# Token choice of a mixture of experts on eight cores: a first weight block multiplied with all rows, and other orders and layouts around it

### What is the reference?

```python
x = x + tanh(g_xattn[0]) * L0_xattn(layernorm(x), ctx)
x = x + tanh(g_ffn[0])   * L0_ffn(layernorm(x))           # ternary weights
x = x + tanh(g_xattn[1]) * L1_xattn(layernorm(x), ctx)    # softmax with a temperature per head
x = x + tanh(g_ffn[1])   * L1_ffn(layernorm(x))           # below: 8 experts, D = 512, I = 2048

def L1_ffn(x, gate_w, w_gate, w_up, w_down):
    k = S // E * 2                                        # 24 of 100 tokens per expert
    affinity = softmax(x @ gate_w.T).transpose            # experts x tokens
    gating, idx = top_k(affinity, k)                      # each expert chooses tokens
    x_in = x[idx]
    h = silu(x_in @ w_gate.T) * (x_in @ w_up.T)
    return scatter_add(gating * (h @ w_down.T), idx)
```

### What was edited?

In the trunk, the values of the second attention are stored by groups of heads, so that the first three groups lie where one ring slot comes. Two pieces are issued after fewer attention rounds. The gate weights are centred (the mean over the 512 inputs taken off), by one matmul and two VectorE operations. In the mixture stage, the residual itself is transposed, without the norm: the logits need only the factor `rstd`, which the exponential applies as its scale. The first gate piece is multiplied with all 100 turned rows and a row of ones, in two parts between the steps of the choice. Its 24 rows are chosen afterwards by a matmul with `choice_of_first`, which holds the norm and the one-hot columns of the first expert. The other products keep their form. The gather is split, first expert first. The rest of it, the choice for the first gate block and the first turning come behind the second up product.

```diff
@@ trunk, sync
         expert_pieces(19, 20, own_slots=False, one_by_one=True)
+        sp.wait_ge(T1.turned_mm, (DC - 1) * ROUNDS)
+        expert_pieces(20, 21, own_slots=False)
+        sp.wait_ge(T1.values_mm, (DC - 1) * ROUNDS)
+        expert_pieces(21, 22, own_slots=False)
         sp.wait_ge(T1.turned_mm, DC * ROUNDS)
         S.load_expert_piece(sp, ONCE[0])
-        expert_pieces(20, 21, own_slots=False)
         sp.wait_ge(T1.pv_mm, DC * ROUNDS)
         S.load_expert_piece(sp, ONCE[1])
-        expert_pieces(21, 22, own_slots=False)
@@ trunk, tensor
+        pe.wait_ge(S.gw_in, 16)
+        nc.tensor.matmul(gate_sums[:, 0:DC * NE], S.ones[:], S.gwT[:].rearrange("p c e -> p (c e)"), start=True, stop=True)
         T1.transpose_tops(tops1)
@@ trunk, vector
+        link(nc.vector.tensor_reduce(S.ffn_small[:, 0:NE], gate_sums[:, 0:DC * NE].rearrange("p (c e) -> p e c", c=DC), axis=AX, op=ALU.add))
+        nc.vector.scalar_tensor_tensor(out=S.gwT[:], in0=S.ffn_small[:, 0:NE].unsqueeze(1).broadcast_to([P, DC, NE]), scalar=-1.0 / D, in1=S.gwT[:],
+                                       op0=ALU.mult, op1=ALU.add)
@@ mixture, tensor
-        keep_busy(nc, S, rb, 10)
-        pe.wait_ge(xs_ready, 1)
+        keep_busy(nc, S, rb, 5)
+        pe.wait_ge(S.x_ready, 1)
         for c in range(DC):
-            last = nc.tensor.transpose(rb[:, c * NQ:(c + 1) * NQ], xs[0:NQ, c * P:(c + 1) * P], S.ident[0:NQ, 0:NQ])
+            last = nc.tensor.transpose(rb[:, c * NQ:(c + 1) * NQ], S.X[0:NQ, c * P:(c + 1) * P], S.ident[0:NQ, 0:NQ])
...
-        keep_busy(nc, S, ob, 4)
+        def first_gate(chunks):
+            for c in chunks:
+                last = nc.tensor.matmul(gu[0:ROWS, 0, :], xT[:, c, :], S.expert_place(0)[:, c * BANK:(c + 1) * BANK], start=(c == 0), stop=(c == DC - 1))
+            return last
+        pe.wait_ge(*S.expert_piece_in(0))
+        pe.wait_ge(pool_own, 7)
+        first_gate(range(2))
         pe.wait_ge(aff_ready, 1)
         nc.tensor.transpose(rb[0:NE, 0:NQ], aff[0:NQ, :], S.ident[0:NQ, 0:NQ]).then_inc(small_turned, 1)
-        keep_busy(nc, S, ob, 9)
+        first_gate(range(2, DC)).then_inc(w_used, 1)
         pe.wait_ge(mask_ready, 1)
...
+        def gather(chunks, experts, place):
+            for c in chunks:
+                last = nc.tensor.matmul(place(c), xs[0:NQ, c * P:(c + 1) * P], hot[0:NQ, experts].rearrange("q e s -> q (e s)"), start=True, stop=True)
+            last.then_inc(gather_mm, 1)
         pe.wait_ge(hot_ready, 1)
-        for c in range(DC):
-            last = nc.tensor.matmul(gu[:, c // 2, (c % 2) * NE * CAP:(c % 2 + 1) * NE * CAP], xs[0:NQ, c * P:(c + 1) * P],
-                                    hot[0:NQ].rearrange("q e s -> q (e s)"), start=True, stop=True)
+        gather(range(DC), FIRST, lambda c: yb[:, NE + c * CAP:NE + (c + 1) * CAP])
+        pe.wait_ge(hot_ready, 2)
+        gather(range(2), OTHERS, lambda c: fb[:, 0, c * REST:(c + 1) * REST])
...
-        pe.wait_ge(xe_low, 1)
-        pe.wait_ge(xe_up, 1)
+        pe.wait_ge(xe_first, 1)
         for n, (matrix, p) in enumerate(ORDER):
...
-            else:
+            elif n > 0:
                 gate_or_up(n)
+                if (matrix, p) == ("up", 1):
+                    gather(range(2, DC), OTHERS, lambda c: fb[:, 1, (c - 2) * REST:(c - 1) * REST])
+                    pe.wait_ge(pool_own, 9)
+                    nc.tensor.matmul(rb[0:ROWS, 0:CAP], of_norm[0:NQ, :], hot[0:NQ, 0, :], start=True, stop=True).then_inc(gather_mm, 1)
+                    turn(0)
...
-                if matrix == "gate" and p >= 1:
-                    if p == 1:
-                        pe.wait_ge(pool_own, 6)
+                if matrix == "gate" and p >= 2:
                     turn(p - 1)
@@ mixture, turn(0), gate part
+                    for t in range(4):
+                        nc.tensor.matmul(fb[:, 0, t * CAP:(t + 1) * CAP], early_rows[:, t * P:(t + 1) * P], choice_of_first, start=True, stop=True)
@@ mixture, scalar
-        act.wait_ge(xT_mm, 1)
-        nc.scalar.copy(xT, rb[:, 0:DC * NQ].rearrange("p (c q) -> p c q", c=DC)).then_inc(xT_ready, 1)
-        nc.scalar.activation(exps[0:NQ, :], yb[0:NQ, 0:NE], ACT.Exp, bias=neg_top[0:NQ, :], accum_out=total[0:NQ, :])
+        nc.scalar.activation(exps[0:NQ, :], yb[0:NQ, 0:NE], ACT.Exp, bias=neg_top[0:NQ, :], scale=norm.rstd, accum_out=total[0:NQ, :])
+        act.wait_ge(w_used, 1)
+        act.wait_ge(rank_mm, 1)
+        nc.scalar.copy(early_rows, gu[0:ROWS, 0, :]).then_inc(early_out, 1)
@@ mixture, vector
         norm.statistics(link)
-        norm.normalise(dve, link, xs[0:NQ, :]).then_inc(xs_ready, 1)
+        dve.wait_ge(xT_mm, 1)
+        nc.vector.tensor_copy(xT[:, :, 0:NQ], rb[:, 0:DC * NQ].rearrange("p (c q) -> p c q", c=DC)).then_inc(xT_ready, 1)
+        norm.invert(dve, link)
...
+        link(norm.scaled(xs[0:NQ, :]))
         dve.wait_ge(exp_done, 1)
...
-        link(nc.vector.tensor_copy(work, rb[0:NE, 0:NQ]))
-            link(nc.vector.max(best[:, 8 * k:8 * k + 8], work))
+            link(nc.vector.max(best[:, 8 * k:8 * k + 8], of_tokens))
```

More of the change, by code:

```diff
@@ L162, in deviation, with invert, normalise, scaled @@
         self.nc.scalar.activation(self.std, self.std, ACT.Sqrt).then_inc(self.std_ready, 1)
-    def normalise(self, dve, link, out):
+    def invert(self, dve, link):
         dve.wait_ge(self.std_ready, self.turn + 1)
         link(self.nc.vector.reciprocal(self.rstd, self.std))
+    def normalise(self, dve, link, out):
+        self.invert(dve, link)
+        return self.scaled(out)
+    def scaled(self, out):
         return self.nc.vector.tensor_scalar(out, self.X[0:NQ, :], self.mean_var[:, 0:1], self.rstd, ALU.subtract, ALU.mult)
@@ L281, in weigh_values @@
             for g in range(HPC):
-                h = c * HPC + g
-                last = nc.tensor.matmul(self.value_banks[c % L][g * DH:(g + 1) * DH, 0:NQ], self.V[0:SIZES[j], j, h * DH:(h + 1) * DH], S.ET[0:SIZES[j], n % 2, g, t, :],
+                last = nc.tensor.matmul(self.value_banks[c % L][g * DH:(g + 1) * DH, 0:NQ], self.V[0:SIZES[j], j, c, g * DH:(g + 1) * DH], S.ET[0:SIZES[j], n % 2, g, t, :],
                                         start=(j == 0), stop=(j == KC - 1), skip_group_check=True)
@@ L1142, in vector @@
         dve.wait_ge(Q.bias_added, 2)
-        residual(T1.y_bank, S.tanh_g[0:NQ, 1:2])
+        nc.vector.scalar_tensor_tensor(out=S.X[0:NQ, :], in0=T1.y_bank[0:NQ, :], scalar=S.tanh_g[0:NQ, 1:2], in1=S.X[0:NQ, :],
+                                       op0=ALU.mult, op1=ALU.add).then_inc(S.x_ready, 1)
+        dve.wait_ge(S.x_ready, 1)
     return Programs(sync, gpsimd, tensor, scalar, vector)
@@ L1151, in mixture_stage @@
     HT, SCATTER_AT = 2 * DOWN_LAG, 3
+    FIRST, OTHERS, REST = slice(0, 1), slice(1, NE), (NE - 1) * CAP
     parts = S.once[0].rearrange("p (n b) -> p n b", n=4)
@@ L1159, in mixture_stage @@
     scatter = S.scatter[:].rearrange("p (e q) -> p e q", e=NE)
-    xT = S.scatter[:, 0:DC * NQ].rearrange("p (c q) -> p c q", c=DC)
-    upto, work, maskT = S.scatter[:, 4 * NQ:5 * NQ], S.scatter[0:NE, 5 * NQ:6 * NQ], S.scatter[0:NE, 6 * NQ:7 * NQ]
-    gwT, gw_in = S.gwT, S.gw_in
+    hot = S.late_end("hot", [P, NE, CAP])
+    ROWS = NQ + 1
+    xT = S.scatter[:, 0:DC * ROWS].rearrange("p (c q) -> p c q", c=DC)
+    upto, work, maskT = (S.scatter[0:rows, DC * ROWS + k * NQ:DC * ROWS + (k + 1) * NQ] for k, rows in enumerate((P, NE, NE)))
+    early_rows = S.scatter[0:ROWS, NE * NQ - BANK:NE * NQ]
+    of_norm = S.late_end("of_norm", [P, ROWS])
+    gwT = S.gwT
     exps, neg_top, total, aff = sb("exps", [P, NE]), sb("neg_top", [P, 1]), sb("total", [P, 1]), sb("aff", [P, NE])
-    best = sb("best", [NE, CAP])
+    top_or_choice = sb("top_or_choice", [P, CAP])
+    best, choice_of_first = top_or_choice[0:NE, :], top_or_choice[0:ROWS, :]
     mask, rank, slot = sb("mask", [P, NE]), sb("rank", [P, NE]), sb("slot", [P, CAP])
-    hot = S.late_end("hot", [P, NE, CAP])
     both = sb("both", [P, ST])
@@ L1210, in gpsimd @@
             nc.gpsimd.tensor_tensor(both[:], both[:], S.ident[:, k * ST:(k + 1) * ST], ALU.add).then_inc(pool_own, 1)
-        pool.wait_ge(gather_mm, 2)
+        nc.gpsimd.memset(xT[:, :, NQ:ROWS], 1.0).then_inc(pool_own, 1)
+        pool.wait_ge(top_ready, 1)
+        nc.gpsimd.tensor_scalar(of_norm[0:NQ, 0:NQ], S.ident[0:NQ, 0:NQ], norm.rstd, None, ALU.mult).then_inc(pool_own, 1)
+        nc.gpsimd.tensor_scalar(of_norm[0:NQ, NQ:ROWS], norm.mean_var[:, 0:1], norm.rstd, -1.0, ALU.mult, ALU.mult).then_inc(pool_own, 1)
+        pool.wait_ge(gather_mm, 3)
         nc.gpsimd.memset(hT[:, :, :, CAP:ST], 0.0).then_inc(zeros_done, 1)
@@ L1226, in tensor @@
         pe.wait_ge(xT_ready, 1)
-        pe.wait_ge(gw_in, 16)
         for c in range(DC):
-            last = nc.tensor.matmul(yb[0:NQ, 0:NE], xT[:, c, :], gwT[:, c, :], start=(c == 0), stop=(c == DC - 1))
```

(70 more changed lines are left out.)

30 lines of the change are left out of this document (14 added, 16 removed).

### Where does the old version spend its time?

One profiled execution on the slowest core, in us unless ns is written; L12 is line 12 of the kernel. 1 busy time (PEld: TensorE's weight loads), 2 busy tenths in 40 slices (PEclk: granted clock), 3 DMA queues, 4 the chain that ended last, 5 costly groups with the idle time before them and its releaser, 6 DMA issues.

```text
span 433.9 us, 7231 instructions; the slowest of 8 cores (430.4 to 433.9 us)
## 1 busy us (share of the span) xinstructions
PE 333.0 (77%) x3039; PEld 177.2 (41%) x3039; DVE 190.1 (44%) x337; ACT 134.5 (31%) x219; POOL 24.8 (6%) x45
## 2 busy tenths in 40 slices
PE   1999989979986997988999567557467465756554
PEld 1997658856655656655433111111111111111121
DVE  2545889886768964644644222111121111121221
ACT  4456766983854873441111010000000000000000
POOL 2000003730000000010000000000000000000000
PEclk9989999999999566998999856656865966585586
DMA  7998346564999985379999999999999999999992
GB/s 187 274 345 315 125 174 220 175 216 193 310 282 350 321 324 161 134 247 334 291 316 338 342 332 350 344 341 347 319 338 343 338 350 341 338 347 328 341 351 72
DMA packets 20474, 124.66 MB, mean 287 GB/s; under 512 B 3110, under 2 KB 4470, under 8 KB 5850
## 3 DMA queue, kind: packets, MB, share of 16 engines
q1 hardware_dynamic: 20442, 124.20, 85.0%
HBM read 123.99 MB, written 0.20 MB: 286 GB/s over the span
## 4 chain that ended last, share of the span: by engine, by line
DMA 49%; PE 37%; DVE 7%; ACT 4%; issue 2%; SPq 0%; DVEq 0%
DMA ring<-in_moe_down 23%; DMA ring<-in_moe_up 15%; DMA ring<-in_moe_gate 8%; PE all_big L567 7%; PE all_big L591 4%; PE all_big L1260 4%; PE all_big L716 3%; PE all_big L261 2%; PE all_big L561 2%; PE all_big L332 2%; PE all_big L143 2%; PE all_big L283 2%; DMA ring<-in_ctx 2%; ACT work L270 1%; DMA ring<-in_ffn 1%
## 5 line engine op out<-in xcount | busy, mean ns | idle before, releaser
L1260 PE MATMUL all_big<-ring,xe 128*32 128x512 f32 x496 | 87.3, 784 | 37.8 <-DMA ring<-in_moe_gate 23.5
L1435 DVE STREAM_TRANSPOSE once<-all_big 128x512 f32<-128x512 f32 x32 | 22.9, 716 | 116.5 <-PE all_big L1260 116.5
L1373 ACT ACTIVATE sg<-all_big 128x96 f32<-128x96 f32 x32 | 8.0, 250 | 173.9 <-PE all_big L1283 173.9
L1260 PE MATMUL all_big<-ring,xs 128*32 128x512 f32 x224 | 38.1, 756 | 29.0 <-DMA ring<-in_moe_down 29.0
L1260 PEld LDWEIGHTS all_big<-ring,xe 128*32 128x32 f32 x496 | 13.7, 124 | 75.0 <-issue 56.4
L1441 DVE STREAM_TRANSPOSE once<-all_big 128x512 f32<-128x512 f32 x32 | 22.9, 716 | 46.7 <-PE all_big L1260 46.7
L567 PE MATMUL all_big<-w,ctxT 128*128 128x512 f32 (+1 forms) x132 | 35.1, 413 | 0.1
L1283 PEld LDWEIGHTS all_big<-once,both 128*32 128x32 f32 x512 | 18.3, 139 | 29.3 <-issue 28.0
L1260 PEld LDWEIGHTS all_big<-ring,xs 128*32 128x32 f32 x224 | 6.3, 119 | 58.4 <-issue 38.3
L567 PEld LDWEIGHTS all_big<-w,ctxT 128*128 128x128 f32 (+1 forms) x132 | 24.1, 188 | 9.2 <-issue 3.7
L591 PE MATMUL all_big<-ctxT,w 128*128 128x362 f32 x96 | 19.5, 376 | 9.0 <-ACT ctxT L761 9.0
(11 more groups left out here) (217 smaller groups left out, 428.1 us busy)
## 6 DMA issues: line engine op xcount, KB each, us to landing
ring<-in_moe_gate SPq DMA_DIRECT2D x31, 1024.0 KB, 32.3
ring<-in_moe_up SPq DMA_DIRECT2D x31, 1024.0 KB, 32.7
ring<-in_moe_down SPq DMA_DIRECT2D x31, 1024.0 KB, 32.7
ring<-in_ffn SPq DMA_DIRECT2D x12, 1024.0 KB, 7.7
ring<-in_kv SPq DMA_DIRECT2D x3, 1024.0 KB, 13.5
ring<-in_wq SPq DMA_DIRECT2D x2, 1024.0 KB, 10.9
ring<-in_wo SPq DMA_DIRECT2D x2, 1024.0 KB, 12.4
ring<-in_ctx SPq DMA_DIRECT2D x4, 361.0 KB, 7.7
```

The lines of the kernel that those rows point to most:

```text
L1260: last = nc.tensor.matmul(bank[t * ST:(t + 1) * ST, :], operand(t), w[:, t * BANK:(t + 1) * BANK], start=start, stop=stop)
L1435: nc.vector.transpose(parts[:, 2 * (p % 2), :], gu[:, 2 * p % 3, :]).then_inc(gate_out, 1)
```

### What were the times without the change?

| what | value |
|---|---|
| median of 3 runs | 434.76 us (433.06 to 438.38) |
| profiled execution, own time | 435.6 us |
| profiled execution, span of the slowest core | 433.9 us |
| spans of the eight cores | 430.4 to 433.9 us |
| mean granted TensorE clock of the cores | 0.802 to 0.824 |
| PE, DVE, ACT, POOL busy | 77%, 44%, 31%, 6% of the span |
| HBM read | 123.99 MB |
| chain that ended last, by engine | DMA 49%, PE 37%, DVE 7%, ACT 4% |

### What did the forecast say?

DMA transfers were taken to set the end. Of a 6.4 us hole filled by early loads, about 3.3 us remain after two dry spells, with trunk work below half a microsecond: 431.4 us, between 428.8 and 435.0.

### Did it help?

The edit saved 0.64% of the run time.

The changed kernel took 431.82 us (median of 20 runs, 430.01 to 434.02) against 434.68 us before (20 runs, 432.69 to 438.38): ratio 0.9936, 95% interval 0.9918 to 0.9954, so 2.8 us faster (2.0 to 3.6). The prediction was 431.4 us. In each of the two later comparisons one run of the kernel before stood far above the others (451.92 and 443.69 us); the ratios leave it out. A ratio is not the quotient of the two medians printed beside it, and differs from it by up to 0.001.

What follows compares the result with a forecast made beforehand.

Steps and rivals of the forecast that it cites:

- The transfers set the end, and a shorter choice counts only where a slot is reloaded earlier.: From about 220 us on: DMA engines fully busy at 339 GB/s; the change brings only as much as it advances that stream.
- The two early loads fill the hole of 6.4 us; that is the ceiling, and part is lost again.: Stream at 180 to 190 us: 4.9 and 1.5 us lost, nearly all filled by loads issued two attention rounds earlier.
- The first gate product frees one slot during the choice.: In the choice of tokens: the first gate product frees one weight slot for reloading; no size of its own given.
- The reload of the second slot comes about 4 us earlier, the third only 0.8.: After the choice: reloads were at 207.74 and 208.60 us; the third waits behind about 3 us of gather and turning.
- The stream runs dry twice for 1 to 2 us; 3.3 of 6.4 us remain.: Weight stream around the slot reloads, at 3.1 us per megabyte: two dry spells leave about 3.3 us of gain.
- The half microsecond at most: In the trunk: the new work added there costs below half a microsecond.
- The rival, 437 us,: First gate block at half clock, or transpose and turning caught behind it: gate 2's reload after 211 us; no separate chance.

### Why was the prediction right, and where its sum was off?

**The main cause.** The end is set by the stream of expert weights, and the stream by the moment at which the slots of used weights can be loaded again. The change fills a hole in that stream at the end of the trunk, and keeps part of it because slots come free sooner. It brought the reload of the second used slot (that of up 1) from 18.2 to 14.9 us after the end of the trunk in the slowest core, because the choice of tokens and the way to the first products became shorter. The end of the trunk is counted from the issue of the load that waits for the attention's last output product. With all of the change in place and 16 filler matmuls added ahead of the product of up 0, that reload and the later ones came 3.6 us later and the kernel took 435.46 us against 434.94 before, ratio 1.0006 (0.9979 to 1.0033), where the changed kernel has 0.9936 (0.9918 to 0.9954). The gain was gone, though the early loads and the early product were still there. In the profiles, the two early loads brought 1.45 to 1.65 MB per core ahead of the trunk's end (4.3 to 4.9 us at 339 GB/s). Of that the stream gave back 0.60 MB in the changed kernel, and all in the kernel with the filler (1.65 MB) and in the one with the early loads alone (1.72 MB).

**"The transfers set the end, and a shorter choice counts only where a slot is reloaded earlier."** Right. From 220 us on the DMA engines were full at 339 GB/s before and after. The megabytes that a core moved around the end of the trunk were 11.33 before and 12.22 with the whole change, which is 2.6 us at that rate against 2.8 us measured. They are rough: the cores of one execution scatter by about 0.5 MB.

**"The two early loads fill the hole of 6.4 us; that is the ceiling, and part is lost again."** The hole closed but for 0.7 us (10 and 234 GB/s became 328 and 300), so 5.7 us were filled in the slowest core, and 4.3 us in the mean of the cores. As an account of the whole change this holds. It does not hold as a worth of the early loads. With the early loads alone the kernel took 436.27 us against 434.94 (ratio 1.0025, 0.9997 to 1.0052): all of the filled hole was given back as 3 us with no transfer at all and a slow stretch around them, since no slot was free. The filled hole is worth nothing without earlier reloads. Nor is it the ceiling of the choice's part: the choice without the early loads took 433.05 against 434.94 (0.9949, 0.9924 to 0.9974), 2.2 us less, which a gain by the filled hole alone does not allow for. What the early loads add to it is not resolved by the times. How the choice alone wins that much stays open: between 9 and 23 us behind the trunk's end it moved only 0.10 MB more than the kernel before, and from the trunk's end to its own it was 1.1 us shorter. Part of its gain may lie in the trunk, whose end scattered from 183.8 to 188.5 us between the profiles.

**"The first gate product frees one slot during the choice."** It did: its reload came at 7.1 us after the trunk's end instead of 14.7. The prediction gave this no term of its own, and none was due. With this reload held back by 4.5 to 6 us, the kernel had the same ratio, 0.9936 (0.9911 to 0.9962); a cost of about a microsecond would hide in the interval. One megabyte early mainly moves the pause from ahead of it to behind it. What the early product does bring is that it no longer stands in front of the product of up 0, where it took 0.86 us before.

**"The reload of the second slot comes about 4 us earlier, the third only 0.8."** In absolute time 4.3 us and 1.5 us, of which 1.1 us are a trunk that ended earlier in that execution. From the trunk's end on it was 3.3 and 0.4 us. Both sizes were a little too large for this core and near the mark for all: in the four cores that kept their clock the two reloads came at 13.2 and 16.9 us, against 17.3 and 18.1 in most cores before. The 3.7 us between them are the rest of the gather and the turning, as the prediction had it. With the two moved behind gate 2 the third reload followed by 0.9 us, the rate from 17 to 20 us after the trunk's end rose from 237 to 344 GB/s, and the kernel took 429.73 us (0.9914, 0.9886 to 0.9943), which the times do not tell from the changed kernel. So in the changed kernel the stream seems to wait last for the third reload, and in the kernel before for the second.

**"The stream runs dry twice for 1 to 2 us; 3.3 of 6.4 us remain."** In the slowest core it ran dry once in earnest: 71 GB/s from 203 to 206 us, 2.4 us lost against 339. The windows beside it, at 298 and 287 GB/s, lost 0.4 and 0.5 us. Together 3.2 us, where the sum had 3.1. But the kernel before had lost 0.4 us in the same windows (320, 374 and 273 GB/s), which the sum left out, so 2.8 us were newly lost. With 5.7 us filled that leaves 2.9 us, where the sum had 6.4 less 3.1. In the mean of the cores it was 4.3 us filled and 1.8 given back. So both terms were put too large, and their errors partly cancel: that the forecast of 431.4 us came within 0.4 us of the 431.82 measured is in part luck. The measured gain is 2.8 us (2.0 to 3.6) against 3.3. The half microsecond at most that the prediction gave the new work in the trunk is not shown by any run, as the trunk's end scatters by more.

**The step that was missed: the clock.** The prediction left TensorE's clock out of its sum and feared it only as a rival, at the first gate block. That block ran at full clock (1.94 and 1.88 us for its two halves, 3.8 in all where the prediction had put 4.4). The clock fell behind it, in the gather and the second product, and only in four of eight cores: granted 0.59 and 0.56 between 198 and 202 us in core 7, 1.00 in core 1. That held the second reload back by 1.65 us in those four, the slowest core among them. The Trainium skill, "TensorE: Matmul & The Clock Gate", section "What's actually happening", says that the throttled state is the default and that activity releases it, and that the moment varies from run to run. The trace agrees: one program got both levels in the same stretch, and the changed kernel runs less filler there. In the five profiled kernels that have the changed kernel's short filler the clock fell there in 26 of 40 cores. With three filler matmuls put back it fell in two of eight, and that kernel took 429.80 us (0.9918, 0.9887 to 0.9948). Whether they are the cure was not settled.

**The rival, 437 us,** needed the third reload behind 211 us. It came at 207.10, as the work of the early product fitted into time in which TensorE had only filler to run. The clock did fall, but not in that block.

### What carries over to other kernels?

When a stream of loads is the limit, list for each load what frees its place, and follow the queue down to the last load that finds the stream idle: only bringing that one forward, with those behind it, moves the end. Filling an earlier hole in the stream, or bringing one earlier load forward by itself, moves the idle time to the next wait. A change that is worth nothing alone may still count beside another, so time each alone and both. Compare the bytes moved in each stretch around a fixed point of the program as well: the stretches showed where the filled hole was given back, though the totals scattered too much to rank close variants.

### What was not expected of the hardware?

The cores of one profiled execution ran the same instructions in the same stretch at different clocks. In the profile before, cores 5 and 7 had it fall in the choice (0.50 from 194 to 196 us and from 196 to 198 us), with their reloads 0.9 us later than those of the other six. In the changed kernel four cores fell, at a costlier place (1.65 us), and with the choice alone all eight. The profile's mean span over the eight cores fell by 4.4 us (432.1 to 427.7), while the time, which is that of the slowest core and a median of many runs, fell by 2.8. In part this is the stream itself: its mean rate from 320 to 370 us was 340 GB/s in the profiled execution before and 344 in that after, with no change in the code of that stretch.
